# Set-up work moved from GpSimd and ScalarE to VectorE, and the first input load moved behind the set-up

**Trace summary.** How to read it: one execution, slowest core, us unless ns; L and a number is a source line. 1 busy time by engine, 2 the same in 40 slices (tenths; PEclk the granted TensorE clock), 3 DMA queues, 4 the chain that set the end, 5 groups by cost and what they waited for, 6 DMA issues and landing times.

```text
span 1702.5 us, 48141 instructions
## 1 busy us (share of the span) xinstructions
PE 1573.8 (92%) x20224; PEld 1084.3 (64%) x20224; DVE 1250.5 (73%) x2565; ACT 1104.1 (65%) x1939; POOL 540.7 (32%) x459
## 2 busy tenths in 40 slices
PE   4689999999999999999999999999999999999967
PEld 1356757576685756667576675757667575765855
DVE  2777778877777877777878777877777787777723
ACT  3758486684957748496684849668485875849412
POOL 3333252333315143332423325242331524333101
PEclk9789999999999999999999999999999999999978
DMA  3011110211121021111201211021121102111110
GB/s 140 13 18 33 31 32 18 42 31 31 33 43 32 15 44 32 31 32 24 50 16 32 44 31 32 22 40 29 31 44 32 32 15 45 30 31 33 32 32 26
DMA packets 251429, 57.83 MB, mean 34 GB/s; under 512 B 223696, under 2 KB 250704, under 8 KB 251088
## 3 DMA queue, kind: packets, MB, share of 16 engines
q1 hardware_dynamic: 241936, 41.95, 13.1%
q10 hardware_dynamic: 9280, 12.81, 2.1%
HBM read 36.38 MB, written 18.35 MB: 32 GB/s over the span
## 4 chain that ended last, share of the span: by engine, by line
PE 75%; DVE 8%; ACT 7%; POOL 4%; issue 4%; SPq 1%; DMA 1%; ACTq 0%; DVEq 0%; POOLq 0%
PE bank L517 18%; PE bank L527 10%; PE chunk L367 9%; PE bank L492 7%; POOL big L1250 4%; PE bank L647 4%; PE chunk L597 3%; PE chunk L625 3%; PE chunk L572 3%; PE bank L466 2%; PE bank L479 2%; PE bank L500 2%; PE bank L472 2%; PE chunk L581 2%; ACT Y L877 2%
## 5 line engine op out<-in xcount | busy, mean ns | idle before, releaser
L517 PE MATMUL bank<-xT,wg 128*128 128x256 f32 x768 | 197.7, 389 | 13.6 <-DVE KS L972 13.2
L517 PE MATMUL bank<-xT,wu 128*128 128x256 f32 x768 | 208.9, 398 | 0.0
L1309 POOL TENSOR_TENSOR SF<-ST,CT 128x256 f32<-128x256 f32 x128 | 82.1, 641 | 322.8 <-DVE ST L1178 322.8
L527 PE MATMUL bank<-wd,hT 128*128 128x256 f32 x768 | 178.2, 385 | 0.0
L517 PEld LDWEIGHTS bank<-xT,wg 128*128 128x128 f32 x768 | 137.5, 189 | 46.4 <-DVE KS L972 25.6
L517 PEld LDWEIGHTS bank<-xT,wu 128*128 128x128 f32 x768 | 135.4, 191 | 32.3 <-issue 12.2
L527 PEld LDWEIGHTS bank<-wd,hT 128*128 128x128 f32 x768 | 143.1, 191 | 19.5
L492 PE MATMUL bank<-qpad,KS 128*64 128x32 f32 x4096 | 140.6, 226 | 7.1 <-DVE KE L1110 4.9
L1250 POOL TENSOR_TENSOR big<-KS,xT 128x512 f32<-128x512 f32 x64 | 73.9, 1187 | 225.0 <-DVE KS L972 225.0
L367 PE MATMUL chunk<-KS,W 128*128 128x512 f32 x320 | 144.6, 598 | 0.0
L492 PEld LDWEIGHTS bank<-qpad,KS 128*64 128x64 f32 x4096 | 130.2, 140 | 16.6 <-issue 11.5
(11 more groups left out here) (160 smaller groups left out, 3566.8 us busy)
## 6 DMA issues: line engine op xcount, KB each, us to landing
smalls<-in_x SPq DMA_DIRECT2D x32, 256.0 KB, 3.0
Y<-in_x SPq DMA_DIRECT2D x32, 256.0 KB, 3.5
out<-fsil ACTq DMA_DIRECT2D x32, 256.0 KB, 2.4
scrA<-AM SPq DMA_DIRECT2D x64, 64.0 KB, 1.9
hat<-scrB SPq DMA_DIRECT2D x32, 128.0 KB, 3.3
hat<-scrF SPq DMA_DIRECT2D x32, 128.0 KB, 3.0
KE<-scrA SPq DMA_DIRECT2D x64, 32.0 KB, 2.3
scrT<-KE SPq DMA_DIRECT2D x16, 128.0 KB, 1.7
```

Source lines behind the costliest of these rows:

```text
L517: q = pe.matmul(o[:, TT_ * n2:TT_ * n2 + TT_], w[:, h, 128 * (n + n2):128 * (n + n2) + 128], x_now[:, h], start=(h == 0), stop=(h == NH - 1))
L527: q = pe.matmul(o[:, 256 * m:256 * m + 256], hT[:, n, 128 * m:128 * m + 128], wd[:, n, :], start=(n == 0), stop=(n == NF - 1))
L1309: pool.tensor_tensor(SF[:, :, :, :], ST[:, :, :, :], fade[:, c].unsqueeze(3).to_broadcast([128, B, NH, N]), ALU.mult).then_inc(*faded.up)
```

**Starting point.**

| what | value |
|---|---|
| time, median of 3 runs | 1708.64 us (1704.06 to 1708.86) |
| profiled execution: its own time, and its span | 1704.06 us, 1702.5 us |
| mean granted TensorE clock | 0.979 |
| busy: TensorE, VectorE, ScalarE, GpSimd | 92%, 73%, 65%, 32% |
| first statistics of the layer norm (VectorE, line 933) start at | 6.80 us |
| first matmul of the program (line 375) starts at | 14.19 us |
| input load, median from issue to landing over 32 loads | 3.0 us |

**Reference program.**

```python
def step(S, inp):
    rt, dt, kt, vt, at, bt = inp
    sa = jnp.einsum('bhij,bhj->bhi', S, at)
    S = S * dt[:, :, None, :] + sa[..., None] * bt[:, :, None, :] + vt[..., None] * kt[:, :, None, :]
    y = jnp.einsum('bhij,bhj->bhi', S, rt)
    return (S, y)
...
gate = jnp.einsum('bsd,hd->bsh', x, wg)
up = jnp.einsum('bsd,hd->bsh', x, wu)
h = jax.nn.silu(gate) * up
ffn = jnp.einsum('bsh,dh->bsd', h, wd)
...
xn = _layernorm(x, axis=-1)            # x: (2, 4096, 256), float32
s = attention(xn, ...)
x = x + s * _silu(ffn(xn, ...))
```

**Change tried.** VectorE now clears the tiles, with memsets that stand ahead of its wait for the constants, and writes the two `AM` masks with copies behind it; the semaphore `clear` is gone and `set` counts 11 steps. GpSimd does nothing in the set-up but wait. All of VectorE, ScalarE, TensorE and GpSimd now wait for the whole of `set` ahead of their first section. SyncE no longer issues the first input load at its start: the constants go first, then it waits for all of `set`, issues the four stores of zeros, and issues the load of tile 0 in its loop behind them.

```diff
-        s_init, s_set, s_clear, s_w, s_ffn, s_zero = (semaphore(n) for n in ("init", "set", "clear", "w", "ffn", "zero"))
+        s_init, s_set, s_w, s_ffn, s_zero = (semaphore(n) for n in ("init", "set", "w", "ffn", "zero"))
@@
-        NSET, NCLEAR = 4, 7
+        NSET = 11
@@ pe_program
             pe.wait_ge(s_init, 80)
             pe.wait_ge(s_set, NSET)
-            pe.wait_ge(s_clear, NCLEAR)
@@ act_program
             act.wait_ge(s_init, 80)
             act.dma_start(W[:, :], d["W"]).then_inc(s_w, 16)
-            for i in range(2):
-                act.activation(AM[i][:, :, :], am0.unsqueeze(1).to_broadcast([128, NP, 256]), ACT.Copy).then_inc(s_set, 1)
             for z, name in zip(ints, ("w_gate", "w_up", "w_down")):
                 act.dma_start(z, d[name]).then_inc(s_ffn, 16)
             act.wait_ge(s_set, NSET)
-            act.wait_ge(s_clear, NCLEAR)
@@ dve_program, mixing(t)
                 if t:
                     dve.wait_ge(*ring.full((t - 1, "KT", NK - 1)))
-                else:
-                    dve.wait_ge(s_set, NSET)
-                    dve.wait_ge(s_clear, NCLEAR)
@@ dve_program, set-up
+            n_set = 0
+            for level, col in ((1.0, 0), (-0.5, 1)):
+                dve.memset(one[:, col:col + 1], level).then_inc(s_set, 1)
+                n_set += 1
+            for z in (TT[:, :, :], ST[:, :, :, :], xT2[1][:, :, :, TT_:TT_ + 1], qpad[0][:, :, :, :, :, :], qpad[1][:, :, :, :, :, :]):
+                dve.memset(z, 0.0).then_inc(s_set, 1)
+                n_set += 1
             dve.wait_ge(s_init, 80)
             dve.tensor_scalar(nvec[:, :, :], vec[:, VEC.index(NEG[0]):VEC.index(NEG[0]) + len(NEG), :], -1.0, None, ALU.mult).then_inc(s_set, 1)
             dve.tensor_copy(ti[:, :], stage).then_inc(s_set, 1)
+            for i in range(2):
+                dve.tensor_copy(AM[i][:, :, :], am0.unsqueeze(1).to_broadcast([128, NP, 256])).then_inc(s_set, 1)
+            assert n_set + 4 == NSET
+            dve.wait_ge(s_set, NSET)
@@ pool_program, mixing(t)
                 if t:
                     pool.wait_ge(*q_made(t - 1))
-                else:
-                    pool.wait_ge(s_set, NSET)
@@ pool_program, set-up
-            for level, col in ((1.0, 0), (-0.5, 1)):
-                pool.memset(one[:, col:col + 1], level).then_inc(s_clear, 1)
-            for z in (xT2[1][:, :, :, TT_:TT_ + 1], ST[:, :, :, :], TT[:, :, :], qpad[0][:, :, :, :, :, :], qpad[1][:, :, :, :, :, :]):
-                pool.memset(z, 0.0).then_inc(s_clear, 1)
-            pool.wait_ge(s_clear, NCLEAR)
+            pool.wait_ge(s_init, 80)
+            pool.wait_ge(s_set, NSET)
@@ sp_program
-            load_x(0)
             sp.dma_start(con[:, :], d["con"][:, 0:384]).then_inc(s_init, 16)
             sp.dma_start(am0, d["con"][:, 384:640]).then_inc(s_init, 16)
             sp.dma_start(stage, d["con"][:, 640:640 + HL * HL]).then_inc(s_init, 16)
             sp.dma_start(vec[:, :, :], d["vec"]).then_inc(s_init, 16)
             sp.dma_start(mask[:, :], d["mask"]).then_inc(s_init, 16)
-            sp.wait_ge(s_clear, NCLEAR)
+            sp.wait_ge(s_set, NSET)
@@ sp_program, the loop
-                if tn:
+                if tn is not None:
                     load_x(tn)
```

**Effect.** Slower: a run takes 0.74% more time than it did.

The changed kernel took 1720.86 us (median of 6 runs, 1711.32 to 1723.89) against 1707.29 us (6 runs, 1704.06 to 1710.43) for the kernel before. The ratio is 1.0074, with a 95% interval of 1.0047 to 1.0099: slower by about 12.6 us (0.0074 x 1707.29; the medians themselves lie 13.6 us apart).

The account below looks back on a forecast made before the run. The first microseconds were taken as a latency chain, not throughput-bound: statistics 8 to 11.7 us later, less 1.6 us from ScalarE, gave +6.4 to +10.1 us; +8.5 us on 1708.64 made about 1717 us, range 1711 to 1724 us.

Parts of the forecast that it names:

- central claim: At the kernel's start, one chain runs from input load to first projections; a delay of that load reaches the end nearly whole.
- The landing: First input load, second half issued at about 11.8 us: it meets the weight loads and lands at 14.8 to 18.5 us.
- the 1.6 us that was to come back: ScalarE before the first scaling: no longer writing the masks, it starts without the earlier hold until 11.97 us, gaining 1.6 us.
- The end of the set-up: VectorE at the start: negated vectors, cast and two masks written behind the constants, finished at about 8.6 us.
- The two masks: VectorE set-up: 1.3 us estimated for each mask of 2048 elements a partition, from 0.96 us for 1536 elements.
- The constants: SyncE's first load after the change: moves up by the input issue's 0.94 us, from 6.52 to about 5.6 us.
- The 6.7 us: Time the last zero stores took during the weight loads, set against a 3.0 us median for landing an input load.
- The better bound: First input load: the weight loads it meets hold the DMA engines until about 20 us.
- The delay of the statistics: First statistics, started at 6.80 us before: start 8 to 11.7 us later, behind the input load.
- The way to no change: Low-clock stretch at 60 to 85 us moves off the chain, returning up to 5.5 us; about 1709 us; within 0.3%: chance 0.16.

**Why the prediction was right in direction and within its range, and where its steps missed.**

The prediction said 1717 us, slower by 8.5 us; measured were 1720.86 us, slower by about 12.6 us. Its central claim held: the change delays the first input load, every later tile starts behind the first one, and the delay reaches the end. The delay was 12.3 us at ScalarE's first key activation (the first fixed place behind the first projections, 36.79 us before and 49.07 us after) and 12.6 us in the time.

The size was in part luck. The prediction added up to +6.4 to +10.1 us, and 12.6 us lies above that; only the wider range, to 1724 us, held it. The landing was put at least 2.9 us too early, the 1.6 us that was to come back did not, and a gain of about 2.2 us that was no term of the sum made up for part of both.

**The main cause.** The load of the first tile was issued behind the weight loads instead of ahead of them, and shared the DMA engines with 4.4 MB of weights. It landed at 21.4 us, and the first statistics started at 21.48 instead of 6.80 us. Moving that load alone, with all the set-up left on GpSimd and ScalarE, made the kernel slower by 0.72% (0.45 to 0.99%), which is the whole 0.74%; putting it back first in the changed kernel gave a ratio to the kernel before of 0.9995 (0.9976 to 1.0014). Holding the weight loads until the input had landed, with everything else as changed, brought the ratio from 1.0074 to 1.0032 and the statistics from 21.48 to 14.25 us. What is left of the delay in that run is the wait for the set-up (up to 7.6 us), the issue of the four zero stores (2.7 us) and the input load itself (issued from 10.38 us, landed at 14.2 us). The first key activation came 7.2 us later than before there, and the time was 5.5 us longer (1.7 to 9.0 us).

**The end of the set-up: right in kind, 1.1 us too late.** About 8.6 us was forecast. The two masks were priced at 1.3 us each from a conversion row and took 2.36 us together. The constants were in at 4.8 us and not at 5.6 us: the last of them was issued 1.1 us earlier (2.58 against 3.64 us), about as forecast, but it also landed faster, in 2.2 us against 2.9 us. The set-up ended at 7.5 us.

**The landing of the input: too early.** This is the term that was mis-sized. The second half of the input was to go out at 11.8 us and to land 3.0 us later, as with free DMA engines, or 6.7 us later, as the last zero stores before: at 14.8 to 18.5 us. Two things were wrong in it.

- The issue itself stalled. The first half of the input, issued at 10.44 us, took 5.74 us to issue, and the second half went out at 16.2 us. From there it needed 5.2 us, inside the 3.0 to 6.7 us, and landed at 21.4 us.
- The 6.7 us is the median of two stores that took 2.8 and 10.6 us. The one of 10.6 us was issued at 6.2 us, 0.3 us ahead of the first weight load, and landed at 16.8 us. So the row already held a store that met the weights at their start and took 10.6 us; 11.8 + 10.6 = 22.4 us would have been the upper bound.

With other places of issue the stall and the flight share the time otherwise, and the landing hardly moves. Issued from 6.64 us on (the load moved behind the zero stores, set-up as before), from 7.50 us on (ahead of the zero stores) and from 10.44 us on (the changed kernel), the input was used from 20.8, 19.8 and 21.5 us on. The last weights were in at 18.8, 19.5 and 18.5 us. The better bound is one that the prediction named and did not use, the DMA engines busy until about 20 us. The delay of the statistics was 14.7 us where 8 to 11.7 us were forecast.

Why the small transfer fares so badly is seen in the packets that each queue moved. In the changed kernel, in the five windows of 1 us from 12 to 17 us, ScalarE's queue (the weights) moved 66, 79, 68, 78 and 63 packets, and SyncE's queue 65, 79, 66, 78 and 63. The two queues took turns packet by packet. But a packet of the weights was 7.7 KB on average (4.42 MB in 576 packets) and one of the zero stores 0.25 KB, so SyncE's queue got 0.02 MB in each window and the weights 0.37 to 0.41 MB. Once the weights were through, SyncE's queue moved 1131 packets between 18 and 19 us. With the input load ahead of the zero stores, its packets of 1 KB took the same turns (62, 63, 68, 62 and 71 against 62, 64, 67, 61 and 71). From that an estimate of the landing follows: on each of the 16 DMA engines the weights are 36 packets, of which 29 had still to move at 11 us, when the input began to, and the 512 KB of input are 32. So the last short packet passes about when the last long one does, and in fact the input landed at 19.7 us and the weights at 19.5 us. The Trainium skill's page "DMA: Bandwidth & Descriptors", section "Queues, rings and completion order", states such a rule: each engine alternates between the queues it has work for, one packet at a time. The counts above agree with it. What they do not explain is the start: no packet of SyncE's queue moved between 7 and 11 us in the changed kernel, although its first store was issued at 7.49 us.

**The 1.6 us that ScalarE was to give back: wrong.** Freed of the masks, ScalarE was to start the scaling at once. It started 1.38 us behind its operand (25.06 to 26.44 us) against 1.62 us before, so 0.24 us came back. The masks had taken ScalarE's first table load with them: it ran at 6.94 us, long before the scaling's operand was ready. The timeline of the kernel before:

```profile
6.94 1.28 ACT L919 ACT_TABLE_LOAD   x1 [6.94 <-DMA mask<-in_mask]
...
8.23 3.71 ACT L919 ACTIVATE AM<-KS 128x2048 f32<-128x2048 f32 x2
```

With the masks gone, the first activation is the scaling, its table load stands behind the wait for the operand, and 1.28 us lie on the chain. In the run with the load moved and the masks left on ScalarE the scaling began 0.13 us behind its operand. The Trainium skill's page "ScalarE: Activation LUTs", section "What ACT_TABLE_LOAD costs", gives 1283 ns for the load and about 1380 ns of drain beside it; the trace agrees on the load, and shows the scaling starting 0.02 us behind it, without a drain. The same holds between two activations of the kernel before: one ends at 43.70 us, a table load runs from 43.71 us, and the next starts at 45.01 us.

**A gain that was not in the sum.** 14.5 us of delay at the scaling were 12.3 us at the first key activation. In between, eight projection matmuls took 6.36 us before, and after they took 1.94 and 1.98 us in two groups of four. TensorE timelines, first of the kernel before, then of the kernel after:

```profile
30.39 6.36 PE L367 MATMUL chunk<-big,W 128*112 128x512 f32 x8 [2.34 <-POOL big L1250]
```

```profile
44.86 1.94 PE L367 MATMUL chunk<-big,W 128*112 128x512 f32 x4 [2.34 <-POOL big L1252]
47.05 1.98 PE L367 MATMUL chunk<-big,W 128*128 128x512 f32 x4 [0.25 <-POOL big L1252]
```

The granted clock reads 1.00, the 2.4 GHz level, in both stretches, and yet the pace of equal matmuls differs by a factor of two: TensorE's own weight loads, one ahead of each matmul, follow each other every 0.85 us before and every 0.43 us after. The rows just ahead are alike in both, two groups of eight matmuls in 2.09 and 1.93 us and then 2.34 us of idle time, so what TensorE did there does not tell them apart. The pace changed at another place in other runs. With the input load put back first, those two groups of eight already ran in 1.14 and 1.04 us from 26.57 us on, which repaid 1.6 us, and the projections repaid 2.2 us more: 2.3 us of delay at the scaling became a lead of 1.5 us at the key activation. With the load ahead of the zero stores the eight took 6.30 us, nothing came back, and the shift stayed at 12.7 us. So this gain is not a property of the change, as far as one trace of each run can show; its cause stays open. The Trainium skill's page "TensorE: Matmul & The Clock Gate", section "What's actually happening", has TensorE at 1.2 GHz after idling and at 2.4 GHz once busy. A pace of exactly half fits that, but no row of these stretches shows a granted clock below 1.00.

**The way to no change: did not come.** The prediction gave a chance that the shift would take the stretch of low granted clock between 60 and 85 us off the chain, and so give back some 5.5 us. It moved along by the same 12 us: 0.60 and 0.67 between 72 and 92 us after, 0.50 and 0.66 between 60 and 80 us before. By the third input load (165.75 us before, 177.20 us after) the shift was 11.5 us, so less than 1 us of it had been absorbed there.

**What stays open.** The two profiled executions differ by 21 us in their own time, and 10 us of that arise behind the last input load (1474.72 us before, 1485.83 us after), where the granted clock of the after run fell lower. The run with the input load first had a low clock there too (0.66 over its last 66 us) at the time of the kernel before, so this is not put down to the change.

**What to carry to other kernels.**

The first load of a pipeline belongs ahead of every bulk transfer, even one in another queue: here a load of 1 KB rows that met 4.4 MB of weights landed 0.2 to 2.9 us behind the last of them, whether it was issued at 6.6 or at 10.4 us. When work is taken off an engine, look at what it covered, such as a table load that then moves behind the first real wait. And a transfer's landing time is read from the window in which it will fly, by when the DMA engines become free, and not from a median: a median of 6.7 us stood here for two stores of 2.8 and 10.6 us.

**What the runs showed of the hardware beyond that.**

- The issue of a DMA can itself stall. The two issues of the first input load took 0.94 us alone, 7.91 us behind four zero stores during the weight loads (5.74 us of it the first), and 1.16 us behind the same stores without the weight loads. With the input ahead of the stores, it was the last two stores that took 7.41 us to issue, where nothing waited for them.
- The clearing of the tiles and the two masks, moved from GpSimd and ScalarE to VectorE, made no measurable difference (ratio 0.9995, 0.9976 to 1.0014) although the first scaling started 2.3 us later. In the one trace of that run the delay was gone by the first key activation, through the pace of the matmuls in between; a cost of up to 2.4 us in the time is not excluded.
